# Last layer norm of a two-layer graph network on the accumulated bank, its scale on the scores, row slots resolved first, attention steps reordered

**Profiler page.** How to read it: one execution, slowest core, us unless ns; L and a number is a source line. 1 busy time by engine, 2 the same in 40 slices (tenths; PEclk the granted TensorE clock), 3 DMA queues, 4 the chain that set the end, 5 groups by cost and what they waited for, 6 DMA issues and landing times.

```text
span 173.1 us, 2281 instructions
## 1 busy us (share of the span) xinstructions
PE 146.2 (84%) x823; PEld 112.6 (65%) x823; DVE 90.8 (52%) x245; ACT 63.4 (37%) x120; POOL 33.4 (19%) x58
## 2 busy tenths in 40 slices
PE   0039979899999999996996678769997999999991
PEld 0037648678788788885873335346676888888880
DVE  1686994999999714540707276843358304020220
ACT  2559121111121112545637811872389505020011
POOL 4199700000001200002002262686000000000000
PEclk9999999999999999999999999978999999999999
DMA  5999999999994000000222040212100000000033
GB/s 160 267 380 388 388 375 390 386 390 382 387 341 142 0 4 0 0 0 2 61 61 60 13 114 4 63 42 59 38 0 0 0 4 0 0 0 0 0 127 127
DMA packets 15168, 22.30 MB, mean 129 GB/s; under 512 B 1051, under 2 KB 5820, under 8 KB 15154
## 3 DMA queue, kind: packets, MB, share of 16 engines
q0 software_dynamic: 9184, 17.94, 36.8%
q1 hardware_dynamic: 5970, 4.18, 8.4%
HBM read 20.15 MB, written 2.10 MB: 129 GB/s over the span
## 4 chain that ended last, share of the span: by engine, by line
PE 67%; DMA 17%; DVE 4%; issue 4%; ACT 3%; POOL 3%; SPq 1%; POOLq 0%; DVEq 0%; ACTq 0%
DMA at_r<-adjT 11%; PE psA L946 8%; PE psB L1177 8%; PE psA L945 8%; PE psB L1178 8%; PE psA L1168 6%; PE psB L914 5%; PE psB L915 5%; DMA x_sb<-x 4%; PE psB L1129 2%; POOL at_r L362 2%; DMA row_r<-adjT,indexr_sb 2%; PE psB L992 2%; PE psA L1003 2%; PE psA L1143 2%
## 5 line engine op out<-in xcount | busy, mean ns | idle before, releaser
L914 PE MATMUL psB<-at_r,hi 128*128 128x512 f32 x64 | 28.2, 440 | 13.3 <-DMA at_r<-adjT 13.2
L503 DVE SCALAR_TENSOR_TENSOR odd<-at_r 128x2048 bf16<-128x2048 f32 x16 | 36.6, 2290 | 1.3
L915 PE MATMUL psB<-at_r,lo 128*128 128x512 f32 x64 | 26.3, 411 | 0.0
L945 PE MATMUL psA<-at_r,hi 128*128 128x512 f32 x64 | 26.1, 408 | 0.0
L1177 PE MATMUL psB<-at_r,y_hi 128*128 128x512 f32 x64 | 25.2, 394 | 0.0
L946 PE MATMUL psA<-at_r,lo 128*128 128x512 f32 x64 | 25.0, 391 | 0.0
L914 PEld LDWEIGHTS psB<-at_r,hi 128*128 128x128 f32 x64 | 12.8, 201 | 18.6 <-DMA at_r<-adjT 15.6
L1178 PE MATMUL psB<-at_r,y_lo 128*128 128x512 f32 x64 | 24.9, 390 | 0.0
L1168 PEld LDWEIGHTS psA<-xw_sb,z_sb 128*128 128x128 f32 x96 | 13.0, 203 | 3.4 <-DVE y_lo L677 1.4
L915 PEld LDWEIGHTS psB<-at_r,lo 128*128 128x128 f32 x64 | 12.9, 201 | 3.0 <-issue 0.5
L1168 PE MATMUL psA<-xw_sb,z_sb 128*128 128x128 f32 x96 | 13.7, 290 | 1.3 <-DVE y_lo L677 0.9
(11 more groups left out here) (186 smaller groups left out, 196.6 us busy)
## 6 DMA issues: line engine op xcount, KB each, us to landing
at_r<-adjT POOLq DMA_DIRECT2D x16, 1024.0 KB, 20.4
x_sb<-x SPq DMA_DIRECT2D x4, 256.0 KB, 4.9
outT<-rt_sb SPq DMA_DIRECT2D x4, 256.0 KB, 2.7
rows<-xw_all SPq DMA_DIRECT2D x3, 256.0 KB, 2.3
rt_sb<-xT SPq DMA_DIRECT2D x1, 512.0 KB, 3.4
rows<-xw_all SPq DMA_DIRECT2D x2, 128.0 KB, 1.9
pattern_r<-pattern POOLq DMA_DIRECT2D x1, 256.0 KB, 3.1
plan_sb<-plan SPq DMA_DIRECT2D x1, 238.5 KB, 6.5
```

What stands on the lines that cost most here:

```text
L503: dve.scalar_tensor_tensor(odd, tile, 0.5, tile, ALU.is_gt, ALU.not_equal, accum_out=b.odd_sb[:, u:u + 1]).then_inc(s_odd, 1)
L914: pe.matmul(bank(4 + c % 2), hi0[:, t, :], rhs, start=(t == 0), stop=False)
L915: mm = pe.matmul(bank(4 + c % 2), lo0[:, t, :], rhs, start=False, stop=(t == T - 1))
L945: pe.matmul(bank(c), hi1[:, t, :], rhs, start=(t == 0), stop=False)
```

**Timings so far.**

| what | value |
|---|---|
| time, median of 3 runs | 175.03 us (173.47 to 176.12) |
| the profiled execution's own time | 174.9 us |
| span of its profile | 173.1 us |
| TensorE busy | 146.2 us (84%) |
| VectorE busy | 90.8 us (52%) |
| ScalarE busy | 63.4 us (37%) |
| chain that ended last, by engine | PE 67%, DMA 17%, DVE 4%, issue 4%, ACT 3%, POOL 3% |

**Computes.**

```python
def gcn(h, adj, W, b):
    x1 = swish((adj @ h) @ W + b)
    return swish((adj @ x1) @ W + b)

def gat(X, A, W, a):
    XW = X @ W
    s_col, s_row = XW @ a[0, :128], XW @ a[0, 128:]
    den = exp(leaky_relu(s_row[:, None] + s_col[None, :], 0.01))
    num = A @ den
    att = where(num != 0, den / where(num != 0, num, 1.0), 0.0)
    return A @ (att @ XW)

x = x + gcn(relu(layernorm(x)), adj, W0, b0)     # x: 2048 x 128, adj: 2048 x 2048, 0 or 1
x = x + gat(relu(layernorm(x)), adj, W1, a1)
```

**Change tried.** The last two groups of tiles (12 to 15) place x in the PSUM bank before the swish comes, and add the turned swish onto it there; the layer norm's statistics and centring read the bank; tiles 12 to 15 are transposed without the scale 1/std, which is applied to their scores and to their XW when these are copied. Row broadcasts are issued in the order 1, 0, 2, at other places; the fourth is made from the scores. The copies of `got` and `gotr` are dropped, the rows' holders are resolved ahead of one of the column marks, and the second row gather is issued behind the first. The selected scores are exponentiated as a column and then broadcast. In the attention, each chunk has a y bank of its own (2, 3, 6, 7), output columns of banks 6 and 7 are spread later, and the dense columns' pieces are taken after the exponential of step 3. The diff, cut to its core:

```diff
     row_bank = (0, 1, 2, 7)
+    row_order = (1, 0, 2, 3)
+    selected = lambda k: bank(2 if k else 0)[:, k * P:(k + 1) * P]
+    y_bank = (2, 3, 6, 7)
     back_bank = lambda g: bank((4, 4, 4, 2, 6)[g])
     turn_bank = lambda g: bank((5, 5, 5, 7, 3)[g])
...
             gather_rows(0)
+            gather_rows(1)
             for g in range(G):
                 pool.wait_ge(s_rows[g], 16)
             pool.wait_ge(s_idx, 1)
             gather_xw(1)
-            gather_rows(1)
             gather_xw(2)
...
+                kept = pay_sb[:, :, 1, group(g)].rearrange("p o (b i) -> p o b i", i=2)
+                if g < 3:
+                    dve.tensor_copy(kept, got).then_inc(s_rcc, 1)
+                else:
+                    scale = rstd[:, group(g)].rearrange("p (b i) -> p b i", i=2).unsqueeze(1)
+                    dve.tensor_tensor(kept, got, scale.to_broadcast([P, 2, len(members(g)) // 2, 2]), ALU.mult).then_inc(s_rcc, 1)
...
+            def centre_statistics(g):
+
+                dve.wait_ge(s_back, g + 1)
+                tile = lambda t: back_bank(g)[:, t % Q * P:(t % Q + 1) * P]
+                for t in members(g):
+                    dve.bn_stats(b.bn_sb[:, t, :], tile(t)).then_inc(s_bn, 1)
+                done_bn[0] = done_bn[0] + len(members(g))
+                dve.wait_ge(s_bn, done_bn[0])
+                for t in members(g):
+                    dve.bn_aggr(b.mv_sb[:, t, :], b.bn_sb[:, t, :]).then_inc(s_bn, 1)
+                done_bn[0] = done_bn[0] + len(members(g))
+                dve.wait_ge(s_bn, done_bn[0])
...
-            residual(3)
-            residual(4)
-            scales(C + 3, group(3))
-            second_norm(4)
+            dve.wait_ge(s_xwa, 2)
+            dve.tensor_copy(xw_all[:, group(2)].rearrange("p (b i) f -> p b i f", i=2), scored(2)[:, :, :, 0:F]).then_inc(s_xwa, 1)
+            centre_statistics(3)
+            dve.tensor_scalar(nbias[:, group(3)], mean[:, group(3)], -1.0, None, ALU.mult).then_inc(s_rstd, 1)
+            centre_statistics(4)
+            dve.wait_ge(s_tr, 3)
+            for i, t in enumerate(members(4)):
+                done = dve.tensor_scalar(h1_sb[0][:, i, :], back_bank(4)[:, t % Q * P:(t % Q + 1) * P], mean[:, t:t + 1],
+                                         None, ALU.subtract)
+            done.then_inc(s_norm, 1)
+            dve.wait_ge(s_std, C + 4)
+            chain.step(dve.reciprocal(rstd[:, part(C - 1)], std[:, part(C - 1)]))
+            dve.wait_ge(s_tr, G)
+            dve.wait_ge(s_ht, 4)
+            dve.tensor_scalar(ht_sb[C - 1][:, within(4)], turn_bank(4)[:, within(4)], 0.0, None, ALU.max).then_inc(s_ht, 1)
             take_scores(3)
             take_scores(4)
...
-            dve.tensor_scalar(lim_sb[:, 1:2], lim_sb[:, 4:5], -1.0, None, ALU.mult)
-            dve.tensor_scalar(lim_sb[:, 2:3], lim_sb[:, 3:4], -1.0, None, ALU.mult).then_inc(s_ends, 1)
+            dve.tensor_scalar(lim_sb[:, 1:3], lim_sb[:, 3:5], -1.0, None, ALU.mult).then_inc(s_ends, 1)
...
-            chain.step(dve.tensor_tensor_scan(whole(scan_sb), seg, whole(flag_sb), 0.0, ALU.mult, ALU.add))
-            dve.sem_inc(s_count, 1)
+            dve.tensor_tensor_scan(whole(scan_sb), seg, whole(flag_sb), 0.0, ALU.mult, ALU.add).then_inc(s_count, 1)
+            dve.wait_ge(s_count, 1)
...
+            chain.step(dve.tensor_tensor(last_sb, counts, plan_sb[:, OFFC], ALU.add))
             dve.wait_ge(s_off, 1)
-            chain.step(dve.tensor_tensor(off_sb[:, 0:3], offsets, plan_sb[:, OFFC], ALU.add))
-            dve.sem_inc(s_offc, 1)
-            chain.step(dve.tensor_tensor(off_sb[:, 3:6], off_sb[:, 0:3], counts, ALU.add))
+            dve.tensor_tensor(off_sb[:, 0:3], offsets, plan_sb[:, OFFC], ALU.add).then_inc(s_offc, 1)
+            chain.step(dve.tensor_tensor(off_sb[:, 3:6], offsets, last_sb, ALU.add))
+            dve.wait_ge(s_offc, 1)
...
-            mark(1, *at_shallow).then_inc(s_hot, 1)
...
             dve.wait_ge(s_got, 1)
-            chain.step(dve.tensor_copy(gotr_sb[lead].rearrange("p v t -> p (v t)"), gotr))
-            chain.step(dve.tensor_tensor(samer_sb[lead], gotr_sb[lead, 0, :],
+            chain.step(dve.tensor_tensor(samer_sb[lead], gotr3[:, 0, :],
                                          plan_sb[lead, SLOTID][:, BLOCKS:BLOCKS + 1].to_broadcast([ROWS, T]), ALU.is_equal))
-            chain.step(dve.tensor_tensor(prodr_sb[lead], gotr_sb[lead, 1:3, :],
+            chain.step(dve.tensor_tensor(prodr_sb[lead], gotr3[:, 1:3, :],
                                          samer_sb[lead].unsqueeze(1).to_broadcast([ROWS, 2, T]), ALU.mult))
-            chain.step(dve.tensor_reduce(resr_sb[lead], prodr_sb[lead], axis=AX.X, op=ALU.add))
-            dve.sem_inc(s_resr, 1)
+            dve.tensor_reduce(resr_sb[lead], prodr_sb[lead], axis=AX.X, op=ALU.add).then_inc(s_resr, 1)
+            dve.wait_ge(s_resr, 1)
...
                                      plan_sb[lead, PARTS], ALU.mult, ALU.add).then_inc(s_idxr, 1)
+            mark(1, *at_shallow).then_inc(s_hot, 1)
+            got4 = got.rearrange("p (b v t) -> p b v t", b=BLOCKS, v=3)
             dve.wait_ge(s_got, 2)
-            chain.step(dve.tensor_copy(got_sb.rearrange("p b v t -> p (b v t)"), got))
-            chain.step(dve.tensor_tensor(same_sb, got_sb[:, :, 0, :],
+            chain.step(dve.tensor_tensor(same_sb, got4[:, :, 0, :],
...
             dve.wait_ge(s_ph, 1)
-            dve.scalar_tensor_tensor(inj_r, ph_r.bitcast(FP32), plan_sb[:, LOW], pq_sb, ALU.mult, ALU.add).then_inc(s_inj, 1)
-            chain.step(dve.tensor_tensor(s_col, res_sb[:, :, 0], plan_sb[:, M1], ALU.mult))
-            dve.tensor_tensor(s_col, s_col, plan_sb[:, M2], ALU.add).then_inc(s_scol, 1)
-            dve.wait_ge(s_es, 1)
+            dve.scalar_tensor_tensor(inj_r, ph_r.bitcast(FP32), plan_sb[:, LOW], bank(1), ALU.mult, ALU.add).then_inc(s_inj, 1)
+            dve.wait_ge(s_cb, 1)
...
-                chain.step(dve.tensor_scalar(d_sb[lead, cols], epss_sb[lead, cols], rowe_sb[lead, 1:2],
+                eps = selected(k)[lead, :] if k else epss_sb[lead, cols]
+                chain.step(dve.tensor_scalar(d_sb[lead, cols], eps, rowe_sb[lead, 1:2],
...
             logits(1)
+            shallow_terms(0)
+            dve.wait_ge(s_pt, 1)
+            dve.scalar_tensor_tensor(scale_sb.rearrange("p (c q) -> p q c", q=Q),
+                                     bank(3).rearrange("p (q c s) -> p q c s", c=C, s=SLOTS)[:, :, :, 0], 0.0,
+                                     eg_sb[:, :, 1].rearrange("p (c q) -> p q c", q=Q),
+                                     ALU.is_gt, ALU.mult).then_inc(s_scale, 1)
+            logits(2)
+            logits(3)
             dve.wait_ge(s_ox, 1)
...
-            chain.step(dve.tensor_tensor(sq_sb, pay_sb[:, :, 1, :], pay_sb[:, :, 1, :], ALU.mult))
-            chain.step(dve.tensor_scalar(sq_sb, sq_sb, SCORE_LIMIT ** 2, None, ALU.is_le))
-            chain.step(dve.tensor_scalar(sq_sb, sq_sb, -1.0, 1.0, ALU.mult, ALU.add))
-            dve.tensor_reduce(b.odd_sb[:, T:T + 1], sq_sb, axis=AX.XY, op=ALU.add).then_inc(s_bad, 1)
-            logits(2)
             dve.wait_ge(s_deephi, 1)
             dve.tensor_tensor(deep_lo, bank(7), deep_hi.bitcast(FP32), ALU.subtract).then_inc(s_deeplo, 1)
             dve.wait_ge(s_ubc, C)
-            for q in range(3, S):
+            for q in range(4, S):
                 logits(q)
...
+            def centre(g):
                 act.wait_ge(s_rstd, C + g + 1)
                 act.wait_ge(s_tr, g - 1)
                 for i, t in enumerate(members(g)):
-                    done = act.activation(h1_sb[g % 2][:, i, :], x_sb[:, t, :], ACT.Identity, bias=nbias[:, t:t + 1],
-                                          scale=rstd[:, t:t + 1])
+                    done = act.activation(h1_sb[g % 2][:, i, :], back_bank(g)[:, t % Q * P:(t % Q + 1) * P], ACT.Identity,
+                                          bias=nbias[:, t:t + 1])
...
+                if g < 2:
+                    act.activation(xw_all[:, lo:hi].rearrange("p (b i) f -> p b i f", i=2), scored(g)[:, :, :, 0:F],
+                                   ACT.Copy).then_inc(s_xwa, 1)
+                else:
+                    act.wait_ge(s_xwa, g)
+                    for i, t in enumerate(members(g)):
+                        done = act.activation(xw_all[:, t, :], scored(g)[:, 0, i, 0:F], ACT.Copy, scale=rstd[:, t:t + 1])
+                    done.then_inc(s_xwa, 1)
 
...
-            for c in range(C - 1):
+            for c in row_order[:3]:
                 rows_back(c)
-            act.wait_ge(s_pqd, 1)
-            act.activation(pq_sb, bank(1), ACT.Copy).then_inc(s_pq, 1)
-            act.wait_ge(s_pq, 1)
-            act.activation(ph_r, pq_sb, ACT.Copy).then_inc(s_ph, 1)
             act.wait_ge(s_resr, 1)
             for i, scale in enumerate((1.0, SLOPE)):
...
-            act.wait_ge(s_cb, 1)
```

(175 more changed lines are left out.)

17 lines of the change are left out of this document (3 added, 14 removed).

**Forecast.** Bound by latency from last swish to attention, then by a nearly full TensorE from mid-attention; 1.8 + 0.7 + 0.7 + 1.0 = 4.2 us off 175.0 gives 170.8 us, range 168.6 to 173.0.

**Outcome.** Change in run time: -2.9%.

| what | before | after |
|---|---|---|
| time, median | 175.23 us (4 executions) | 169.57 us (4 executions, 169.06 to 170.22) |
| ratio of the times | | 0.9707, 95% interval 0.9667 to 0.9748 |
| span of the profile | 173.1 us | 167.9 us |
| its execution's own time | 174.9 us | 169.83 us |
| mean granted clock of TensorE in the profile | 0.990 | 0.995 |

A forecast was written before the change was run, and what follows sets the result against it.

The forecast's parts named there:

- Scores 1.6 us earlier, from the dropped residual add, a broadcast moved away and the scale taken off the path: Last swish to scores: residual add (0.43 us) and about half of 1.98 us of broadcasts go, transposition starts unscaled; 1.6 us earlier.
- First denominators 1.8 us earlier: Scores to attention's first denominators: 0.86 us of matmuls and a 0.32 us copy go, broadcasts cost 0.4; 1.8 us earlier.
- The dropped copy on the columns' way: Before the first denominators: the copy of 0.32 us falls out of the chain, and its twin for the rows.
- The second row gather, 0.7 us: Attention step 2: the 3.16 us gather, issued ahead of an XW gather, lands in time; some 0.7 us gained.
- A clock dip like the one before: TensorE's clock of 0.83 over 10 us costs about 1.7 us; a like dip was expected after the change.
- A y bank per chunk, 0.7 us: Attention: removes the 1.14 us wait for low parts of y; counted as 0.7 us because that step's exponential ends late.
- Logits ahead of the dense columns, about 1 us: Attention: taking logits 2 and 3 ahead of the dense columns should give about 1 us more.
- Late steps starved of work, the way to be slower: Late attention steps: without the 24 matmuls beside them TensorE might starve, 5.5 us idle against 4.2 gained, about 176.3 us.

**Why the prediction was right, and where its terms were not.**

The forecast was 170.8 us, from 4.2 us of gain; measured were 169.57 us, and in the traces 5.76 us from the last swish to the last product's end. The direction and the range were right, the terms less so.

The main cause of the measured gain is the shorter way from the last swish to the first denominators: 3.31 of the 5.76 us. Of these, 2.48 us were gained up to the offsets, and two parts of that were taken back one at a time. With the old layer norm put back into the changed kernel, the scores' extremes came 1.64 us later and the end 1.68 us. With the row broadcasts and the injection of x (`inject(0)`) put back to their old places, the extremes came 0.89 us and the offsets 1.33 us later. Together the two are more than 2.48 us. If nothing else counts up to the offsets, the layer norm is worth 2.48 - 1.33 = 1.15 us in the old order against 1.64 in the new one, an estimate: broadcasts in front of its transposition hide a part of what it saves.

The run with the old places ended 4.03 us later, but 2.7 us of that are no gain over the kernel before. It left TensorE idle for 1.77 us ahead of the offsets, and the clock fell to 0.50 behind that; the kernel before has 16 matmuls in this place and kept its clock at 1.00 there.

The second cause is the clock: 1.46 us from the first use to the dense columns, told below.

- *Scores 1.6 us earlier, from the dropped residual add, a broadcast moved away and the scale taken off the path.* The mechanism was right; measured were 1.99 us at the extremes.
- *First denominators 1.8 us earlier.* This term was mis-sized: 3.31 us. Its own parts (1.6 for the scores, 0.86 for two broadcasts gone from between extremes and bounds, 0.32 for a copy, less 0.4 for broadcasts ahead of the offsets) add up to 2.4 us, and the forecast put 1.8 without saying why. From extremes to bounds 0.43 us were gained, not 0.86; from bounds to offsets the way took 2.13 us against 2.19, so the broadcasts there cost nothing, as they took the place of 16 matmuls in a wait for VectorE's counts. Behind the offsets 0.83 us more were gained, which the forecast had only as the copy. The traces show there that the plain sums are ready about 0.3 us sooner behind the offsets, with fewer breaks, and that another copy, of 0.60 us, no longer stands ahead of their high parts; no run isolated this.
- *The dropped copy on the columns' way.* With both copies and the old order of resolving put back, the end did not move (73.26 against 73.35 us behind the last swish). The prediction took the copy's 0.32 us for a gain because the chain before had it; in the changed kernel the copy had slack: the chain there goes over ScalarE's queue behind the plain sums.
- *The second row gather, 0.7 us.* Issued first in the kernel before and nothing else changed, it gave a ratio of 0.9959 (0.9910 to 1.0009). Issued last in the changed kernel, it cost 1.10 us at the first use. It is a limit that would have become binding, not a gain by itself; between the first denominators and the first use 0.12 us were gained in all.
- *A clock dip like the one before.* This step failed. In the profiled execution of the kernel before, TensorE was granted 0.50 of its clock (1.2 of 2.4 GHz) at 116 to 118 us, after 0.34 us of work in the 2 us from 112; after the change it had 1.10 us of work in its thinnest 2 us there, and stayed at 1.00. From the first use to the dense columns 1.46 us were gained (2.92 against 4.38 us). The clock accounts for that: in the five traces in which it stayed at 1.00 there, this stretch took 2.92 to 2.94 us, and in the three in which it fell, the changed kernel with its gather issued last among them, 4.31 to 4.46 us. What spared the changed kernel the dip stays open: with the gather issued first in the kernel before, and nothing else, the clock still fell. In 20 executions of the kernel before that ran beside the experiments the mean granted clock was 0.98 to 1.00, median 0.9875; in four of the changed kernel 0.994 to 1.00. The six executions of the kernel before at 0.995 or more have a mean span of 173.05 us, the other fourteen 174.01 us: about 1 us between these two groups goes with the clock.
- *A y bank per chunk, 0.7 us.* With two banks in turn put back, and the 24 matmuls put back beside the steps, the end came 0.58 us later. The wait of 0.94 us for the low parts before is gone, but TensorE still waits 0.52 us at that step for the exponential.
- *Logits ahead of the dense columns, about 1 us.* From the dense columns' start to the end 0.87 us were gained, 0.6 of them by the y banks; that leaves about 0.3 us for the rest, which no run isolated. Before, TensorE's only waits behind the dense columns were 0.39 us for the exponential of step 3 and the 0.94 us for the low parts, so the logits could not bring 1 us there.
- *Late steps starved of work, the way to be slower.* It did not happen: behind the wait of 0.52 us TensorE was busy without a break from 129 to 159 us, and the 24 matmuls moved behind the steps cost next to nothing.

The too small terms (1.5 us at the denominators, 1.5 us of clock) outweighed the too large ones (0.6 of the gather, 0.7 of the logits, 0.1 of the y banks): 4.2 + 3.0 - 1.4 = 5.8 us. That the forecast came within 1.3 us of the measured time is in part luck, as errors of both signs met.

On the clock, the Trainium skill ("TensorE: Matmul & The Clock Gate", Part 1: The HAM clock gate) says that low activity gates the engine to 1.2 GHz and that the monitor runs free of the kernel, so that the same kernel shows different numbers of slow matmuls at its start. This case agrees in that the clock differs between executions of one kernel: the kernel with the late gather ran at a mean clock of 0.99 in one execution and at 0.999 to 1.00 in three.

**What to carry to other kernels.**

Where an engine must wait for another's short chain, put work there that has to be done anyway: both kernels had matmuls in the wait for the counts and kept their clock there, and a variant that left this wait empty lost some 2.7 us more than the 1.33 us by which its offsets were late. Taking back a part of a change can make such a gap that neither kernel has, so look for one before a run's loss is called the part's worth. A copy or a gather on the old chain is a gain only if it is still on the chain once the rest of the change is in; look for the queue that will come last then. Compare traces from an event that the change does not touch, and read the granted clock beside it, since both the start and the clock differ between executions of one kernel.

**What the runs showed of the hardware.**

The lower clock came behind waits of 2 us or less and outlasted them. In the variant that left TensorE without work in the wait for the counts, after a wait of 1.77 us in a stretch of 2 us with 0.23 us of work, the granted clock was 0.50 for the next 6 us although the engine was then busy throughout, and 24 matmuls took 2.75 us instead of 1.57. In all four executions of that kernel the mean clock was 0.98 to 0.986; one of them has a trace. A wait of 2.00 us elsewhere, with the gather issued last, was followed by the low level in the traced execution, and the other three ran at 0.999 to 1.00. With the old layer norm in the changed kernel, a stretch of 2 us with 0.08 us of work left the clock at 1.00 in the traced execution, while the other three had means of 0.97 to 0.99. What decides between these is left open.
